# Sums of squares on GpSimd, one TensorE matmul a block, with transfers and head norms moved

### What is the reference?

```python
# x: [16, 2048, 1024]; layernorm over the last axis; ffn hidden size 4096; 8 heads of 128
x = x + 0.5 * ffn(layernorm(x), W1, b1, W2, b2, scale)
x = x + attn(layernorm(x), gamma, w_qkv, w_out)
x = x + 0.5 * ffn(layernorm(x), W1, b1, W2, b2, scale)

def attn(x):                       # causal, scores scaled by 128 ** -0.5
    xn = x / l2norm(x) * 1024 ** 0.5 * gamma
    ...
def ffn(x):                        # tokens 1..16 of x make low-rank additions to the weights
    even, odd = x[:, 1:17:2], x[:, 2:17:2]
    m1 = (even[:, :4, :, None] * odd[:, :4, None, :]).reshape(-1, 4096, 1024)
    m2 = (even[:, 4:, :, None] * odd[:, 4:, None, :]).reshape(-1, 1024, 4096)
    h = gelu(x @ (W1 + scale * m1).T + b1)
    return h @ (W2 + scale * m2).T + b2
```

### Which lines change?

The squares of a block are written in float32 to buffers that share the memory of the output evictions (evt, in pb). GpSimd adds the eight of them and writes the sum as bfloat16 (sqt), and TensorE does one matmul on it. The slots of the squares and the means move. This holds for the 14 blocks that are normalized inside a feed-forward stage; the two at the start, those at the head of attention and those ahead of f2 keep eight matmuls. Stores of the first tile of f2 and the loads that follow them move to the first pass of the second tile; the loads of the second tile move into the next sequence's f1. The first half of f2's slab 1 gets a place of its own (F_ahead) and is loaded before slab 0 is made. Residual additions go ahead of slab making, the order of slab 4 against the activation sums is changed, reloads of kept slabs wait for single stores, and the head norms come later in the order of attention.

```diff
+NORM_AFTER = (3.5, 6, 7, 7, 7, 4.5, 5, 3.5)
+BOUND_AFTER = ((5.5, 7, 8.5), (10, 12, 13.5), (10.5, 12.5, 14), (10.5, 12.5, 14), (10.5, 12.5, 14), (7.5, 8.5, 9.5), (8, 9.5, 10.5),
+               (6, 7.5, 8.5))
...
-                self.after((4.0, 2.5, 1.5, 1.5)[nb], ("sq", kind, h, nb))
+                self.after((6.0, 4.5, 3.0, 1.5)[nb], ("sq", kind, h, nb))
...
-                late = 1.5 if 2 <= h < 5 else 0
-                self.after(3.5 + late, ("norm", kind, h))
+                self.after(NORM_AFTER[h], ("norm", kind, h))
                 if kind == "k":
-                    for t, what in ((5.5, "bound"), (7, "root"), (8.5, "shift")):
-                        self.after(t + 2 * late, (what, h))
+                    for t, what in zip(BOUND_AFTER[h], ("bound", "root", "shift")):
+                        self.after(t, (what, h))
...
+        F_ahead = pb[:, 2048:6144].bitcast(F32)
...
+            def ln_squares_sum(st, seq, n0, half):
+                k = (st, seq, n0)
+                b = ln_places(st, n0)[4]
+                bank_free(b)
+                pe.wait_ge(g["sqp"].sem, g["sqp"].at((k, CC - 1)))
+                pe.matmul(ps[b][:, :], meanb[:, :], sqt[:, half * 512:(half + 1) * 512], start=True,
+                          stop=True).then_inc(g["sq_mm"].sem, g["sq_mm"].up((k, CC - 1)))
+                freed[b] = ("var", k)
...
-                if 2 <= slot < 10:
-                    ln_square(*a, slot - 2)
-                if slot == 12:
+                if slot == 17:
+                    ln_squares_sum(*a, 0)
                     ln_mean(*a)
-                if 24 <= slot < 32:
-                    ln_square(*b, slot - 24)
-                if slot == 28:
+                if slot == 29:
+                    ln_squares_sum(*b, 1)
                     ln_mean(*b)
...
+            def square_ahead(f, ti, st, seq, n0, cc, before=None):
+                k = (st, seq, n0)
+                r_ready(act, st, seq, n0, cc)
+                if cc == 0:
+                    act.wait_ge(g["rap"].sem, g["rap"].at((f, ti, 0, 3, 4)))
+                if cc < 4 and before is not None:
+                    act.wait_ge(g["sqp"].sem, g["sqp"].at((before, cc + 4)))
+                if cc >= 4:
+                    act.wait_ge(g["sqp"].sem, g["sqp"].at((k, max(1, cc - 4))))
+                act.activation(evt[1 + cc % 4][:, :], rsl(cc, n0), AF.Square).then_inc(
+                    g["sq"].sem, g["sq"].up((k, cc)))
...
-                if slot < 8:
-                    ln_square(*a, slot)
-                if slot == 13:
+                if 2 <= slot < 10:
+                    square_ahead((st, seq), ti, *a, slot - 2)
+                if slot == 18:
                     ln_musq(*a)
...
-                if 22 <= slot < 30:
-                    ln_square(*b, slot - 22)
+                if 15 <= slot < 23:
+                    square_ahead((st, seq), ti, *b, slot - 15, a)
...
                             make_slab(feed[3])
                         act_sums(f, ti, p, 1)
+                        if new:
+                            make(feed[4], 0)
                         if a:
                             ln_var(*a)
                         if new:
-                            make_slab(feed[4])
+                            make(feed[4], 1)
...
+                            if j > 0:
+                                residual_add(f, ti, p, j - 1, 5)
+                                if p == 0:
+                                    residual_add(f, ti, p, j - 1, 6)
                             if new and j < 3:
                                 make(feed[5 + j], 0)
...
-                            if j > 0:
-                                residual_add(f, ti, p, j - 1, 5)
-                                if p == 0:
-                                    residual_add(f, ti, p, j - 1, 6)
...
+            def square_sum(st, seq, n0, cc, half):
+                k = (st, seq, n0)
+                acc = evt[0]
+                pool.wait_ge(g["sq"].sem, g["sq"].at((k, cc)))
+                if cc == 1:
+                    one = evt[1]
+                else:
+                    one = acc
+                    pool.wait_ge(g["sqp"].sem, g["sqp"].at((k, cc - 1)))
+                out = sqt[:, half * 512:(half + 1) * 512] if cc == CC - 1 else acc[:, :]
+                pool.tensor_add(out, one[:, :], evt[1 + cc % 4][:, :]).then_inc(g["sqp"].sem, g["sqp"].up((k, cc)))
...
-                        if st == "f2" and ti == 1 and p == 0 and seq + 1 < BPC:
-                            refill(seq, 0, 6)
-                            refill(seq, 0, 7)
+                        if st == "f2" and ti == 1 and p == 0:
+                            for oc in range(CC):
+                                store(seq, 0, oc)
+                            if seq + 1 < BPC:
+                                for oc in range(CC):
+                                    refill(seq, 0, oc)
+                        if st == "f1" and seq > 0 and ti == 0 and p == 0:
+                            pool.wait_ge(g["wbt"].sem, g["wbt"].at(((seq, "f1", 2), 1)))
+                            for oc in range(CC):
+                                refill(seq - 1, 1, oc)
                         if a:
-                            for n in (a, b):
+                            for half, n in enumerate((a, b)):
+                                for cc in range(1, CC):
+                                    square_sum(*n, cc, half)
                                 for j in range(7):
                                     ln_sum(*n, j)
...
-                            if st == "f2" and p == 1 and (seq + 1 < BPC or ti == 0):
+                            if st == "f2" and ti == 1 and p == 1 and seq + 1 < BPC:
                                 store(seq, ti, 2 * j)
                                 store(seq, ti, 2 * j + 1)
-                                if seq + 1 < BPC and j > 0:
-                                    refill(seq, ti, 2 * j - 2)
-                                    refill(seq, ti, 2 * j - 1)
...
-                if idx == 0:
-                    for i in range(12, 16):
-                        stored(sp, (seq, st, i), i)
+                stored(sp, (seq, st, idx), idx)
+                if idx < 3:
+                    over = (13, 15, 14)[idx]
+                    stored(sp, (seq, st, over), over)
...
-                    if k > 0:
-                        sp.wait_ge(g["wbt"].sem, g["wbt"].at((FEED[k - 1], half)))
+                    if (st, idx, half) == ("f2", 1, 0):
+                        sp.wait_ge(g["pv_mm"].sem, g["pv_mm"].at((seq, LAST_G[31])))
+                        sp.wait_ge(g["rs_mm"].sem, g["rs_mm"].at((seq, 31, 1)))
+                    elif k > 0:
+                        user = FEED[k - 2] if (st, idx, half) == ("f2", 2, 0) else FEED[k - 1]
+                        sp.wait_ge(g["wbt"].sem, g["wbt"].at((user, half)))
```

More of the change, by code:

```diff
@@ L72 @@
     "add", "var", "sub", "xnd", "nmax", "nprod", "nneg", "recip", "hi", "lo", "comb", "take", "oaev", "resa", "wbt", "zero",
-    "tsum", "ssum", "rad", "rap", "addp", "xnp",
+    "tsum", "ssum", "rad", "rap", "addp", "xnp", "sqp",
 )
-DMA_SIGS = ("ini", "late", "xs0", "xs1", "xs2", "fl0", "fl1", "wc0", "wc1", "wc2", "last") + tuple(
+DMA_SIGS = ("ini", "late", "xs0", "xs1", "xs2", "fl0", "fl1", "fa", "wc0", "wc1", "wc2", "last") + tuple(
     f"xl{i}" for i in range(8)) + tuple(f"st{i}" for i in range(8)) + tuple(
@@ L172, in settle @@
         for t, item in sorted(self.due, key=lambda d: d[0]):
-            if t <= self.now and not (self.open and item[0] in ("norm", "bound")):
+            held = self.open and item[0] in ("norm", "bound")
+            held |= item[0] in ("bound", "root", "shift") and any(
+                i[0] in ("norm", "bound", "root") and i[-1] == item[-1] for _, i in later)
+            if t <= self.now and not held:
                 self.items.append(item)
@@ L247, in attn_order @@
     o.settle()
+    for h in range(HEADS):
+        assert o.items.index(("root", h)) < [i[:4] for i in o.items].index(("s", h, 0, 0))
     return o.items
@@ L338, in act_12, with f32_half, f32_landed @@
             return arena[:, c0:c0 + w]
+        def f32_half(feed, half):
+            return F_ahead if feed[1:] == ("f2", 1) and half == 0 else F[half]
+        def f32_landed(feed, half):
+            return g["fa" if feed[1:] == ("f2", 1) and half == 0 else f"fl{half}"]
         def quarter(slot, u):
@@ L1026, in make @@
                         stored(dve, feed, over)
-                dve.wait_ge(g[f"fl{half}"].sem, g[f"fl{half}"].at(feed))
+                landed = f32_landed(feed, half)
+                dve.wait_ge(landed.sem, landed.at(feed))
                 odd = odd_at(st, seq)
@@ L1033, in make @@
                     i = dve.scalar_tensor_tensor(wt[:, c0:c0 + 512], ps[4][:, :], odd[:, n * 8 + cc: n * 8 + cc + 1],
-                                                 F[half][:, k * 512:(k + 1) * 512], ALU.mult, ALU.add)
```

(17 more changed lines are left out.)

### What does the profiler show before the change?

The page is one execution under the profiler, slowest core; times in us unless marked ns, Lnnn a source line. Parts: engine busy times, 40 slices in busy tenths (PEclk is TensorE's granted clock), DMA queues, the critical chain, the costliest instruction groups (busy, mean ns, idle before and its releaser), DMA issues.

```text
span 2752.7 us, 41765 instructions; the slowest of 8 cores (2736.1 to 2752.7 us)
## 1 busy us (share of the span) xinstructions
PE 2585.8 (94%) x12280; PEld 1152.7 (42%) x12528; DVE 1600.2 (58%) x2194; ACT 1202.3 (44%) x1967; POOL 618.9 (22%) x507
## 2 busy tenths in 40 slices
PE   4999999999998899999989999999999989999999
PEld 1444444444443344444434444444444433444444
DVE  5666434857666766633466664266666767666313
ACT  3334334457676233433522433344667742243332
POOL 0143152200001114325231351431000020236113
PEclk9999999999999999999999999999999999999999
DMA  6795231201001268652296742212100104676223
GB/s 189 224 270 162 92 108 62 47 16 32 16 13 35 70 211 247 198 177 93 77 255 229 241 152 87 92 51 43 32 17 17 39 9 138 199 255 200 82 92 108
DMA packets 58068, 321.73 MB, mean 117 GB/s; under 512 B 6528, under 2 KB 6656, under 8 KB 25088
## 3 DMA queue, kind: packets, MB, share of 16 engines
q1 hardware_dynamic: 43648, 281.29, 31.8%
q0 software_dynamic: 14208, 37.75, 6.6%
HBM read 251.92 MB, written 83.89 MB: 122 GB/s over the span
## 4 chain that ended last, share of the span: by engine, by line
PE 74%; DVE 14%; issue 7%; DMA 2%; ACT 2%; DVEq 0%; SPq 0%; ACTq 0%; POOL 0%; POOLq 0%
PE ps L549 29%; PE ps L575 17%; PE ps L638 7%; DVE wb L1033 5%; PE ps L681 4%; PE ps L634 4%; PE ps L695 4%; PE ps L605 2%; DVE wb L1065 2%; DMA xn<-wall 1%; PE ps L473 1%; PE ps L496 1%; PE ps L712 1%; DVE xn L995 1%; DVE R L1093 1%
## 5 line engine op out<-in xcount | busy, mean ns | idle before, releaser
L549 PE MATMUL ps<-xn,wb 128*128 128x512 bf16 x4011 | 922.2, 383 | 31.1 <-DVE wb L1033 10.1
L575 PE MATMUL ps<-arena,wb 128*128 128x512 bf16 x3513 | 788.1, 380 | 26.5 <-DVE R L1093 22.7
L549 PEld LDWEIGHTS ps<-xn,wb 128*128 128x128 bf16 x4096 | 402.5, 99 | 533.5 <-issue 69.8
L836 ACT ACTIVATE arena<-ps,small 128x512 bf16<-128x512 f32 x512 | 351.4, 687 | 546.7 <-PE ps L549 537.2
L575 PEld LDWEIGHTS ps<-arena,wb 128*128 128x128 bf16 x3584 | 350.0, 98 | 464.3 <-issue 55.1
L1033 DVE SCALAR_TENSOR_TENSOR wb<-ps,oddc,xn 128x512 bf16<-128x512 f32 x512 | 347.1, 743 | 217.4 <-PE ps L496 156.8
L1336 POOL TENSOR_TENSOR R<-R,pb 128x512 f32<-128x512 f32 x192 | 254.7, 1328 | 771.3 <-ACT pb L854 713.4
L932 ACT ACTIVATE pb<-ps,negm 128x512 bf16<-128x512 f32 (+3 forms) x640 | 369.3, 623 | 134.5 <-PE ps L681 94.0
L1076 DVE TENSOR_TENSOR arena<-arena 128x1024 bf16<-128x1024 bf16 x64 | 46.5, 726 | 414.5 <-ACT arena L836 414.5
L638 PE MATMUL ps<-xn,wb 128*128 128x512 bf16 x1000 | 247.6, 379 | 5.8 <-ACT arena L898 2.1
L1336 POOL TENSOR_TENSOR R<-R,arena 128x512 f32<-128x512 f32 x96 | 128.7, 1342 | 491.7 <-ACT arena L851 425.0
(11 more groups left out here) (100 smaller groups left out, 2125.1 us busy)
## 6 DMA issues: line engine op xcount, KB each, us to landing
xn<-wall SPq DMA_DIRECT2D x128, 1024.0 KB, 7.2
kept<-wb SPq DMA_DIRECT2D x64, 1024.0 KB, 9.8
wb<-kept SPq DMA_DIRECT2D x64, 1024.0 KB, 5.3
wb<-wall POOLq DMA_DIRECT2D x16, 1024.0 KB, 9.5
outT<-R POOLq DMA_DIRECT2D x24, 512.0 KB, 9.1
R<-xT SPq DMA_DIRECT2D x16, 512.0 KB, 11.3
R<-xT POOLq DMA_DIRECT2D x16, 512.0 KB, 13.6
outT<-R SPq DMA_DIRECT2D x16, 256.0 KB, 6.9
```

The lines of the kernel that those rows point to most:

```text
L549: m = pe.matmul(ps[i][:, :], wt[:, cc * 512 + i * 128: cc * 512 + (i + 1) * 128], xsl(st, cc, t0 + nh * 512), start=(cc == 0), stop=(cc == ...
L575: m = pe.matmul(ps[b][:, :], wt[:, x % 2 * 512 + x // 2 * 128: x % 2 * 512 + x // 2 * 128 + 128], act_block(blk, x), start=(pos in (0, 1, ...
L836: act.activation(dst, ps[i][:, :], AF.Gelu, bias=b1c[:, hc:hc + 1]).then_inc(g["gelu"].sem, g["gelu"].up((f, ti, p, n, nh, i)))
```

### What were the times without the change?

| | |
|---|---|
| time, median | 2754.67 us |
| profiled execution, its own time | 2754.52 us |
| its span, slowest core (core 4) | 2752.7 us |
| mean granted TensorE clock, share of full | 0.989 |
| busy: PE, DVE, ACT, POOL | 2585.8, 1600.2, 1202.3, 618.9 us |
| busy, share of the span | 94%, 58%, 44%, 22% |
| chain that ended last: PE, DVE, issue, DMA | 74%, 14%, 7%, 2% |

### Faster or slower?

The kernel now needs 1.7% less time.

The kernel after takes 0.9833 of the time of the kernel before (95% interval 0.9805 to 0.9862): some 46 us less, about 2708 us. Runs in which the cores of one die ran at a lower granted clock are left out of every ratio here, so the plain median of the four runs of after, 2935.06 us, is not used.

A forecast was written before the change was run, and what follows sets the result against it. The prediction took TensorE, busy 94% of the span, to set the pace, so matmuls removed and its waits count. Sum: 2754.7 - 21 (matmuls) - 17 (head norms) - 8 (additions, half slab) + 6 (new costs), about 2715 us, range 2690 to 2745.

The forecast's parts named there:

- Residual additions ahead of slab making: Feed-forward output steps: with the half slab ahead, gives back some of 22.7 us and of slab waits, say 8 us.
- 98 matmuls at 0.22 us, 21 us: Feed-forward passes: 14 blocks drop from eight squares matmuls to one each, saving 21 us on TensorE's path.
- the near tie at the second mean: Feed-forward passes: GpSimd's additions end near 51 us, TensorE comes at about 52 us; say 4 us of new waits.
- Head norms later, 17 us: Attention: later head norms take away most of TensorE's 15.3 and 7.6 us of waits, say 17 us.
- the reloads moved into the slab loading: Next sequence's slab loading: the reloads moved there may cost 2 us.
- the half slab ahead: Feed-forward slabs: with the residual additions moved, gives back some of 22.7 us and of slab waits, say 8 us.
- The squares' own wait, 25.9 us, stays: TensorE's wait for squares: 25.9 us stays, most of it at the untouched start, 15.7 us before the first.
- GpSimd holds up VectorE too, and the time ends near 2765 us: All seven pairs: GpSimd misses the second mean; additions and reloads hold up VectorE's slabs, some 8 us a pair.

### Why the time was right and its parts were not

The prediction's 2715 us (2690 to 2745) held the measured 2708 us, but by luck: its terms missed in opposite directions and made up for each other. The main cause of the gain is an order on VectorE that the prediction gave a part of 8 us.

**Residual additions ahead of slab making: priced far too low, and the main cause.** The prediction gave "some" of the additions' 22.7 us of waits and of the slab waits, 8 us in all. With only the additions put behind the slab's first half again, the kernel took 0.9940 of the time of before instead of 0.9833: 29 of the 46 us were gone. With the additions alone moved in the kernel before, it took 0.9929, 20 us less. So the order is worth 20 to 29 us. The 0.68 us addition that frees a bank for TensorE stood behind a slab half of 2.7 us on VectorE. The wait for additions fell from 22.7 to 4.9 us, and the output steps of the first tile from 439.8 to 410.1 us on core 0. The prediction had the row and its releaser; the step that failed was to take only a part of a wait whose cause the diff takes away in whole.

**98 matmuls at 0.22 us, 21 us: the count and the price were right, the cost beside it was not.** By start-to-start distance 98 matmuls make 21 us; the 0.38 us of the row would have given 37 us. The prediction saw the near tie at the second mean, where TensorE needs GpSimd's sums, and put 4 us on it. TensorE in fact waited 12.0 us there, in all seven pairs. With the squares put back on TensorE the kernel was 15 us slower than after; with the second mean two groups later the wait went and the kernel was 14 us faster than after. Core 0 shows both in the hidden groups of pass 1: 492.6 us with the squares on TensorE, 480.5 after, 464.6 with the later mean. So the squares were worth 28.0 us there and the tie took 15.9 of them. The 28.0 are more than 21, and the rest would be the matmuls' own waits for ScalarE, by an estimate: a pass of the second tile took 61.7 us before, while 57.4 us with the later mean and 14 matmuls at 0.216 us make 60.4.

The tie was lost for two reasons. The prediction had GpSimd end near 51 us into the pass and TensorE come at about 52; in the pass below GpSimd ended at 55.8 us and TensorE came at 54.8. GpSimd's timeline in f2's first tile, pass 1, of after (core 0; the pass begins at 1053.6):

```profile
1090.24 1.27 POOL L1367 TENSOR_TENSOR pb<-pb,arena 128x512 f32<-128x512 f32 x1 [1.76 <-ACT arena L805]
...
1097.12 1.28 POOL L1367 TENSOR_TENSOR sqt<-pb,arena 128x512 bf16<-128x512 f32 x1 [0.46 <-ACT arena L805]
1098.35 1.27 POOL L1351 TENSOR_TENSOR tC<-R 128x512 f32<-128x512 f32 x1
1099.77 9.64 POOL L1354 TENSOR_TENSOR tC<-tC,R 128x512 f32<-128x512 f32 x6
```

First, the additions of squares wait for ScalarE, which makes one square a group (0.46 us before most of them, 1.76 before one). Second, the last six chunk sums take 9.64 us, 1.61 each, where the first took 1.27 and those of the kernel before 1.28 in the mean. They end at 1109.4, while TensorE stood ready at 1108.4. VectorE's timeline beside it:

```profile
1089.14 0.69 DVE L1119 TENSOR_TENSOR arena<-arena 128x1024 bf16<-128x1024 bf16 x1
...
1101.50 1.75 DVE L1115 TENSOR_TENSOR arena<-arena 128x1024 bf16<-128x1024 bf16 x1
1103.18 1.75 DVE L1117 TENSOR_TENSOR arena<-arena 128x1024 bf16<-128x1024 bf16 x1
```

VectorE's activation sums take 1.75 us beside GpSimd's chunk sums and 0.69 at 1089.14, where GpSimd is idle: each engine makes the other slower. The Trainium skill's page "SBUF — State Buffer", section "Who interferes with whom", says that a VectorE instruction with two inputs in SBUF contends with a GpSimd instruction that reads SBUF; the trace agrees, with 1.75 against 0.69 us on one side and 1.61 against 1.27 on the other.

**Head norms later, 17 us: wrong, they gave nothing.** With their delays put back alone, the kernel took 0.9833 of before, just as with them. The wait for head squares fell by 10.1 us, from 15.3 to 5.2, but TensorE waited 8.0 us behind the exponentials instead of 0.7. The bound now came late for ScalarE, which takes its root ahead of the next exponentials and sat idle 2.66 us for it at the first of these waits. The later order also left the wait for the bounds as it was, 7.8 us against 7.6, where the prediction wanted most of it gone. The failed step was to count a wait as removed without asking what waits for the thing that is put later.

**Transfers: 2 us of cost for the reloads moved into the slab loading, a part of 8 us for the half slab ahead, no gain for the rest. The gain lay in that rest.** With all the transfers put back the profiled execution was some 10 to 12 us longer by die median, and the slowest core 13 to 22. TensorE then waited 3.5 to 7.7 us on every core, at the end of f2's first tile, for a kept slab that is loaded again, and in the second sequence 1.97 us for GpSimd's normalization (core 0); after has neither wait (at most 0.5 us). The half slab ahead gave nothing that shows: the first hidden groups of f2, where it is used, took 65.0 to 65.6 us over all cores with it and 65.0 to 65.3 with the transfers put back. Nor did the moved reloads cost 2 us: the first hidden groups of the second sequence's f1, beside which they run, took 59.2 to 65.7 us with them and 59.6 to 67.7 with the transfers put back.

**The squares' own wait, 25.9 us, stays:** right in the main. It is 23.1 us after, of which 16.2 lie before the first matmul; 12 of the 20 waits, short ones inside the passes, went with their matmuls.

**GpSimd holds up VectorE too, and the time ends near 2765 us:** this way to be slower did not come, though half of it did. VectorE became 76 us busier with as many instructions, but it is busy 62% of the span, and where it frees TensorE's banks the new order put the short addition first.

The parts do not add up exactly (29 or 20 us, 15, 0 and 10 to 20 against 46); additions and transfers share f2's pass 1. Its output steps in the first sequence took 57.3 us before, 57.4 with the additions alone moved, 53.7 with all but the additions, and 51.3 after (core 0).

### What carries over to other kernels?

When a busy, in-order engine both frees banks for TensorE and prepares later work, put the short instruction that frees a bank first: 0.7 us behind 2.7 us cost 20 to 29 us here, as much as 98 matmuls. Count a wait as gone only after asking what waits for the thing that was put later. A matmul taken off TensorE pays in full only if the engine that takes over ends well before TensorE asks: the near tie took back more than half of the gain here, and moving the slot by two groups was enough to get it.

### What did the hardware show beside that?

A wait of 2.3 us on TensorE sometimes cost more than itself. In tile 1, pass 1, of f1's first sequence, core 5 and core 0 of the kernel after both waited 2.3 us for GpSimd. The windows from just before the end of that wait to the end of the hidden groups (us, then busy time by engine, granted clock, DMA share, GB/s), core 5 first:

```profile
438.00:444.70 6.70, 6.03 (x18) 2.34 (x19) 1.07 (x1) 1.17 (x2) 0.53 (x1) 0.75 0.01 2
```

and core 0:

```profile
437.70:443.00 5.30, 4.60 (x19) 2.04 (x20) 1.10 (x1) 1.17 (x2) 0.56 (x1) 1.00 0.01 3
```

On core 5 the granted clock of the stretch was 0.75, so a part of it ran at 1.2 GHz, and the hidden groups of that pass took 61.7 us; on core 0 it was 1.00, 2.4 GHz throughout, and they took 60.0. Of the 24 passes of this kind on the eight cores, 16 took 61.6 to 61.9 us and 8 took 60.0 to 60.2. The Trainium skill's page "TensorE: Matmul & The Clock Gate", section "What's actually happening", says that the clock has these two states and is set by how busy the engine has been recently; the trace agrees in that the fall came behind a wait, and shows that the same wait on two cores can end either way. With the second mean later, the wait and the fall both went, and the hidden groups of that pass took 57.4 us.
